# A two-layer graph kernel: the first three groups are turned before they are centred, and the second chunk of masks is taken positive part first

**Profile.** The page is one execution under the profiler, slowest core; times in us unless marked ns, Lnnn a source line. Parts: engine busy times, 40 slices in busy tenths (PEclk is TensorE's granted clock), DMA queues, the critical chain, the costliest instruction groups (busy, mean ns, idle before and its releaser), DMA issues.

```text
span 380.6 us, 8102 instructions
## 1 busy us (share of the span) xinstructions
PE 375.1 (99%) x3111; PEld 293.7 (77%) x3111; DVE 230.2 (60%) x739; ACT 196.5 (52%) x435; POOL 53.1 (14%) x97
## 2 busy tenths in 40 slices
PE   7999999999999999999999999999999999999996
PEld 7999999888888888888888888885445555454496
DVE  5989998998778778778768768757101110110112
ACT  4999796677677677686686686642201000000000
POOL 3821110032040030010120120111310000000000
PEclk9999999999999999999999999999999999999999
DMA  7799999809999679402967964000899950000000
GB/s 248 65 107 142 113 108 108 87 2 186 110 108 108 70 69 109 42 1 16 94 59 73 90 61 49 0 0 0 83 111 105 132 97 0 29 28 0 30 29 28
DMA packets 9567, 27.57 MB, mean 72 GB/s; under 512 B 1352, under 2 KB 2248, under 8 KB 9416
## 3 DMA queue, kind: packets, MB, share of 16 engines
q0 software_dynamic: 5760, 20.97, 54.5%
q1 hardware_dynamic: 3496, 6.24, 5.0%
q10 hardware_dynamic: 288, 0.07, 0.1%
HBM read 88.08 MB, written 2.11 MB: 237 GB/s over the span
## 4 chain that ended last, share of the span: by engine, by line
PE 97%; DMA 1%; ACT 1%; DVE 1%; issue 0%; SPq 0%; POOL 0%
PE acc L926 29%; PE aux L1003 29%; PE aux L929 26%; PE acc L986 2%; PE aux L858 2%; PE aux L823 2%; PE acc L934 2%; PE acc L932 2%; DMA x<-x_dram 1%; PE aux L865 1%; ACT M L380 1%; PE aux L849 1%; PE acc L954 0%; PE acc L945 0%; PE acc L871 0%; DVE st L516 0%
## 5 line engine op out<-in xcount | busy, mean ns | idle before, releaser
L926 PE MATMUL acc<-XAB,pos 128*128 128x258 f16 x1008 | 223.3, 273 | 0.1
L929 PE MATMUL aux<-XAB,neg 128*128 128x258 f16 x896 | 197.7, 272 | 0.0
L398 ACT ACTIVATE key<-s_row,bsj 128x512 fp8e4<-128x512 f32 x192 | 123.6, 718 | 29.2 <-DVE neg L633 28.9
L926 PEld LDWEIGHTS acc<-XAB,pos 128*128 128x128 fp8e4 x1008 | 97.7, 97 | 13.9 <-issue 1.7
L929 PEld LDWEIGHTS aux<-XAB,neg 128*128 128x128 fp8e4 x896 | 87.1, 97 | 11.4
L1003 PE MATMUL aux<-M,h 128*128 128x512 fp8e4 x384 | 83.9, 379 | 0.0
L1003 PEld LDWEIGHTS aux<-M,h 128*128 128x128 f16 x384 | 37.6, 98 | 44.0
L804 DVE TENSOR_TENSOR tt<-acc,b 128x128 f32<-128x128 f32 x32 | 7.3, 285 | 94.1 <-PE acc L986 94.1
L626 DVE TENSOR_TENSOR pos<-M,key 128x512 uint32<-128x512 uint32 x64 | 44.1, 690 | 23.7 <-PE aux L929 17.2
L495 ACT ACTIVATE uT<-aux 128x512 f32<-128x512 f32 (+2 forms) x10 | 5.1, 512 | 102.9 <-PE aux L1003 95.6
L633 DVE TENSOR_TENSOR neg<-M,pos 128x512 uint32<-128x512 uint32 x64 | 44.3, 692 | 2.2
(11 more groups left out here) (108 smaller groups left out, 291.0 us busy)
## 6 DMA issues: line engine op xcount, KB each, us to landing
M<-adj_dram POOLq DMA_DIRECT2D x32, 512.0 KB, 14.6
XAB<-adj_dram POOLq DMA_DIRECT2D x8, 512.0 KB, 20.0
x<-x_dram SPq DMA_DIRECT2D x8, 256.0 KB, 4.8
out_dram<-x SPq DMA_DIRECT2D x7, 256.0 KB, 2.0
s_row<-s_dram SPq DMA_DIRECT2D x1, 1280.0 KB, 8.8
s_row<-s_dram SPq DMA_DIRECT2D x1, 512.0 KB, 11.6
out_dram<-x SPq DMA_DIRECT2D x1, 128.0 KB, 1.8
out_dram<-x SPq DMA_DIRECT2D x2, 64.0 KB, 1.6
```

Source lines behind the costliest of these rows:

```text
L398: last = a(key[:, o + k * IG:o + (k + 1) * IG].bitcast(F8), s_row[:, g * IG:(g + 1) * IG], ACT.Relu, bias=bsj[:, j:j + 1], scale=BIG, satu ...
L926: mm(acc[b][:, 0:2 * W], dp, XA[:, j, :, :].rearrange("p k w -> p (k w)"), start=first, stop=end, skip_group_check=True)
L929: last = mm(aux[b][:, 0:2 * W], dn, XB[:, j, :, :].rearrange("p k w -> p (k w)"), start=first, stop=end, skip_group_check=True)
```

**Timings so far.**

| what | before |
|---|---|
| time, median of 3 | 382.48 us |
| time of the profiled execution | 382.43 us |
| its span | 380.6 us |
| PE busy | 375.1 us (99%) |
| DVE busy | 230.2 us (60%) |
| ACT busy | 196.5 us (52%) |
| PE busy, 0 to 10 us | 7.57 us |
| PE / DVE / ACT busy, 10 to 20 us | 10.00 / 9.89 / 9.97 us |
| PE / DVE busy, 30 to 50 us | 20.00 / 19.86 us |
| PE / DVE busy, 70 to 80 us | 9.90 / 9.46 us |
| DMA share, 50 to 60 us | 1.02 |
| share of PE in the chain that ended last | 97% |

**Reference program.**

```python
h = relu(layernorm(x)) @ W0.T
s_i, s_j = h @ a[:128], h @ a[128:]
e = leaky_relu(s_i[:, None] + s_j[None, :], 0.2)
x = x + softmax(where(adj > 0, e, -9e15), axis=1) @ h
h = relu(layernorm(x))
x = x + relu(((adj * adj) @ h) @ W1 + b1)
```

**Patch.** Groups 0 to 2 of x are transposed on TensorE as they land (turn_whole_x), and their negated means are added to the transposed tiles by a matrix multiply of the broadcast mean column with the identity (take_means); ScalarE applies the Relu while it copies the result out of PSUM (centred_turned), in place of 12 Relus over single tiles, one copy of its own and two copies on VectorE. The node sum on TensorE now covers tiles 12 to 31 only. For tiles 0 to 11 VectorE reduces the turned groups against a row of deviations that goes through DRAM and comes back broadcast, and adds the three results to the sum, after the masks of group 0; the one multiply that uses the sum moves behind group 0. Chunk 1, like chunk 0 before it, is multiplied for all positive masks first and then for the negative ones; in group 0 the low half of XA follows each high tile, the first mask is split ahead of Gs, and ScalarE makes one key of chunk 1 in place of two before the exponentials. The warm-up has 7 multiplies in place of 14.

```diff
-SUMS = (8, 16, NJ)
+SUMS = (16, 24, NJ)
 LATE = (NJ - NT * NB) // 4
 AHEAD = 3
-WARM = 14
+WARM = 7
...
-        hT = work[:, 0:NT * IG]
-        products = work[:, NT * IG:NT * IG + QB * F]
+        HELD = 2 * NT
+        hT = work[:, 0:HELD * IG]
+        products = work[:, HELD * IG:HELD * IG + QB * F]
+        rs_row = hc[:, 0:NT * IG]
...
+        def cols_bank(g):
+
+            return (aux[1], aux[2], acc[0])[g]
+
+        def turned_at(g):
+
+            return (g if g < HELD else g - NT) * IG
...
+                if k == 0:
+                    sp.wait_ge(rs_squared, 1)
+                    sp.wait_ge(row_here, 16)
+                    for q in range(P // 32):
+                        sp.dma_start(rows[q][0:NT * NB, :],
+                                     rs_squares[q * 32:q * 32 + NT * NB, :]).then_inc(rs_sent, 16)
+                    sp.wait_ge(rs_sent, 16 * (P // 32))
+                    sp.dma_start(rs_row[:, :],
+                                 s_dram[0:NT * NB * P].partition_broadcast(P)).then_inc(rs_here, 16)
...
-            for q in range(XQ):
-                act.wait_ge(nm_made, q + 1)
-                for j in range(q * QB, (q + 1) * QB):
+            def centre(g):
+                act.wait_ge(nm_made, g // 2 + 1)
+                for j in range(g * NB, (g + 1) * NB):
                     ins = a(hc[:, j * F:(j + 1) * F], x[:, j * F:(j + 1) * F], ACT.Relu, bias=nm[:, j:j + 1])
-                    if j % NB == NB - 1:
-                        ins.then_inc(hc_made, 1)
-                if q == 0:
-                    act.wait_ge(wa_summed, 1)
-                    a(wa[:, :], aux[3][:, 0:2 * F + 2], ACT.Copy).then_inc(wa_made, 1)
-                    act.wait_ge(ht_turned, 1)
-                    a(hT[:, 0:IG], acc[0][:, :], ACT.Copy).then_inc(ht_by_act, 1)
-                if q == 2:
-                    act.wait_ge(si_turned, 1)
-                    a(s_turned[0:NB, :], acc[3][0:NB, 0:P], ACT.Copy).then_inc(s_turned_made, 1)
+                ins.then_inc(hc_made, 1)
+
+            def centred_turned(g):
+                act.wait_ge(x_centred, g + 1)
+                a(hT[:, turned_at(g):turned_at(g) + IG], turned_bank(g)[:, :], ACT.Relu).then_inc(ht_by_act, 1)
+
+            act.wait_ge(wa_summed, 1)
+            a(wa[:, :], aux[3][:, 0:2 * F + 2], ACT.Copy).then_inc(wa_made, 1)
+            centred_turned(0)
+            centred_turned(1)
+            centre(3)
+            centred_turned(2)
+            centre(4)
+            centre(5)
+            act.wait_ge(si_turned, 1)
+            a(s_turned[0:NB, :], acc[3][0:NB, 0:P], ACT.Copy).then_inc(s_turned_made, 1)
+            centre(6)
+            centre(7)
...
+                    if m == 0 and j < NB - 1:
+                        last.then_inc(first_high, 1)
...
-            keys(0, 1, end=2)
+            keys(0, 1, end=1)
...
-            keys(0, 1, first=2)
+            keys(0, 1, first=1)
             for c in range(NCH - 1):
                 high_of_f(2 * c + 2)
                 high_of_f(2 * c + 3)
                 if c == 0:
-                    act.wait_ge(ht_turned, AHEAD + 1)
-                    act.wait_ge(projected, 1)
-                    a(hT[:, 0:IG], turned_bank(AHEAD)[:, :], ACT.Copy).then_inc(ht_by_act, 1)
+                    act.wait_ge(ht_turned, 1)
+                    a(hT[:, turned_at(AHEAD):turned_at(AHEAD) + IG], turned_bank(AHEAD)[:, :],
+                      ACT.Copy).then_inc(ht_by_act, 1)
...
             statistics(1)
             statistics(2)
-            turned_x(1)
             dve.wait_ge(cols_summed, 1)
             dve.wait_ge(x_devs, 1)
             dve.wait_ge(consts, 5)
             scores_of(0).then_inc(si_made, 1)
             statistics(3)
-            turned_x(2)
             dve.wait_ge(cols_summed, 2)
...
-                dve.wait_ge(xab_high, 2 * c + 2 if c else m + 1)
+                if m:
+                    dve.wait_ge(xab_high, 2 * c + 2 if c else m + 1)
                 for j in range(c * NB, (c + 1) * NB):
+                    if m == 0 and j < NB - 1:
+                        dve.wait_ge(first_high, j + 1)
+                    elif m == 0:
+                        dve.wait_ge(xab_high, 1)
...
+            split_pos(0, 0, 0)
             dve.wait_ge(rsc_made, 1)
             dve.wait_ge(f_made, 2)
             dv.tensor_tensor(Gs[:, :].rearrange("p (k j) -> p k j", k=2), Fs[:, :].rearrange("p (k j) -> p k j", k=2),
                             rsc[:, :].unsqueeze(1).to_broadcast([P, 2, NJ]), ALU.mult).then_inc(g_made, 1)
-            split_pos(0, 0, 0)
...
+            dv.transpose(rs_squares[:, :], rs[:, :]).then_inc(rs_squared, 1)
...
-            dve.wait_ge(lone_summed, 1)
-            dv.tensor_copy(lone[:, 0:F], aux[3][:, 0:F]).then_inc(lone_made, 1)
             dve.wait_ge(row_here, 16)
             keys(1, 0, NCH)
+            dve.wait_ge(rs_here, 16)
+            for g in range(NT):
+                if g:
+                    dve.wait_ge(nodes_scaled, g)
+                dv.tensor_tensor_reduce(out=tt[:, 0:IG], in0=hT[:, turned_at(g):turned_at(g) + IG],
+                                        in1=rs_row[:, g * IG:(g + 1) * IG], scale=1.0, scalar=0.0, op0=ALU.mult,
+                                        op1=ALU.add, accum_out=nsum[:, g:g + 1]).then_inc(nodes_scaled, 1)
+            dve.wait_ge(nodes_scaled, NT)
+            for g in range(NT):
+                dve.wait_ge(sum_here, g + 1)
+                dv.tensor_scalar(sumT[:, :], sumT[:, :], nsum[:, g:g + 1], None, ALU.add).then_inc(sum_here, 1)
...
+                if not paired:
+                    dve.wait_ge(lone_summed, 1)
+                    dv.tensor_copy(lone[:, 0:F], aux[3][:, 0:F]).then_inc(lone_made, 1)
...
-                              start=(j == 0), stop=(j == NJ - 1), skip_group_check=True)
+                              start=(j == NT * NB), stop=(j == NJ - 1), skip_group_check=True)
                 if hi == NJ:
                     last.then_inc(nodes_summed, 1)
+
+            def turn_whole_x(g):
+                pe.wait_ge(x_here[g], 16)
+                for b in range(NB):
+                    j = g * NB + b
+                    mm(turned_bank(g)[:, b * P:(b + 1) * P], x[:, j * F:(j + 1) * F], ident[:, :],
+                       start=(b == 0), stop=False, is_transpose=True, skip_group_check=True)
+
+            def take_means(g):
+                pe.wait_ge(nm_made, g // 2 + 1)
+                for b in range(NB):
+                    j = g * NB + b
+                    last = mm(turned_bank(g)[:, b * P:(b + 1) * P], nm[:, j:j + 1].to_broadcast([P, P]), ident[:, :],
+                              start=False, stop=(b == NB - 1), skip_group_check=True)
+                last.then_inc(x_centred, 1)
 
             pe.wait_ge(consts, 2)
             for _ in range(WARM):
                 mm(aux[1][:, 0:P], ones[:, :], ones[:, :], start=True, stop=True, skip_group_check=True)
+            pe.wait_ge(ident_made, 1)
+            for g in range(NT):
+                turn_whole_x(g)
...
-            turn_x(0)
-            turn_x(1)
+            take_means(0)
+            take_means(1)
             pe.wait_ge(wa_made, 1)
             pe.wait_ge(ht_by_act, 1)
             cols(0)
+            take_means(2)
+            pe.wait_ge(ht_by_act, 2)
+            cols(1)
             pe.wait_ge(w0t_here, 16)
             project_x(0)
-            turn_x(2)
             pe.wait_ge(si_made, 1)
             nc.tensor.transpose(acc[3][0:NB, 0:P], s_cols[:, 0:NB], ident[:, :]).then_inc(si_turned, 1)
-            pe.wait_ge(ht_by_dve, 1)
-            cols(1)
-            pe.wait_ge(x_devs, 1)
-            sum_nodes(0, SUMS[0])
+            pe.wait_ge(ht_by_act, 3)
+            cols(2)
+            pe.wait_ge(hc_made, 1)
+            pe.wait_ge(x_devs, 2)
+            sum_nodes(NT * NB, SUMS[0])
             pe.wait_ge(s_turned_made, 1)
             first_row()
             project_x(1)
-            pe.wait_ge(ht_by_dve, 2)
-            pe.wait_ge(cols_read, 1)
-            cols(2)
-            pe.wait_ge(x_devs, 2)
+            pe.wait_ge(x_devs, 3)
+            pe.wait_ge(hc_made, 3)
             sum_nodes(SUMS[0], SUMS[1])
 
             pe.wait_ge(smax_made, 1)
             mm(aux[2][:, 0:P], ones[:, :], tt[:, 0:P], start=True, stop=True,
                skip_group_check=True).then_inc(smax_spread, 1)
-            pe.wait_ge(hc_made, NG)
+            pe.wait_ge(hc_made, NG - NT)
             pe.wait_ge(x_devs, XQ)
             sum_nodes(SUMS[1], SUMS[2])
-            turn_x(AHEAD)
             pe.wait_ge(less_max, 1)
             project_x(2)
+            turn_x(AHEAD)
...
+                    if isinstance(t, int) and t == NCH and b == NB - 1:
+                        pe.wait_ge(lone_made, 1)
...
-            def first_chunk():
+            def parted_chunk(c):
+                o = (c % 2) * CH
                 pe.wait_ge(f_cols, 1)
-                pe.wait_ge(pos_made, 1)
-                pe.wait_ge(xab_made, 1)
```

(90 more changed lines are left out.)

**Predicted.** TensorE, busy 99% of the span, was taken to bound the kernel. From 382.5 us, 2.8 us saved in the head and 0.8 us given back made 380.5 us, range 379.2 to 382.2 us.

**Outcome.** The edit cost 1.3% of the run time.

The changed kernel took 387.88 us, median of 4 runs (387.56 to 389.56), where 380.5 us was predicted; the kernel before took 382.6 us in the same comparison. The ratio is 1.0127, 95% interval 1.0078 to 1.0175: 1.3% slower. In the comparison of the experiments the kernel before ran at a granted clock under 1.0 in 13 of its 25 runs (up to 392.58 us), so the text compares with the median of the 12 others, 382.6 us, beside the ratios.

The account below looks back on a forecast made before the run.

Parts of the forecast that it names:

- Given back behind group 0: At the turn to group 1, VectorE's added reductions and additions make the first mask late; TensorE waits about 0.8 us.
- the way to the other side: VectorE never regains 3 us and the deviations' row lands late; TensorE waits 4 us, 383.7 us; chance of slower 0.09.
- VectorE's work itself: Behind group 0's masks, three reductions over 512 columns and three additions on VectorE, estimated at 3 us.
- The first chunk starts 2.8 us earlier: Head: TensorE could reach the first chunk about 3.3 us earlier; with VectorE's savings, it starts some 2.8 us earlier.
- The first scores: Head: with x turned as it lands, the first scores on TensorE, at 9.97 us before, come 1 us earlier.
- the eight Relus: Head: before the change, eight Relus, 2.44 us, were said to precede the first turned group.
- The savings of TensorE and VectorE: Head: TensorE 1 us and 2.3 us; VectorE two copies of 0.67 us and another 1 us from the low half.
- The parted chunk 1 keeps the gain: Group 0: chunk 1, multiplied in parted order, keeps the first chunk's 2.8 us earlier start.

**Why the prediction was wrong.**

The main cause: the row of deviations, which VectorE needs for its part of the node sum, goes to DRAM and back only behind the trip of the row of scores. VectorE waits 3.58 us for it, TensorE stands still with it and then runs at half clock. With all of VectorE's work in place and the trip of that row moved ahead in the queue, beside the load of the row of scores, the kernel took 382.1 us in place of 387.9 us; the kernel before takes 382.6 us. A copy of the changed kernel with a longer warm-up, measured on the same chip as that run, took 388.6 us.

- **Given back behind group 0: 0.8 us, with no term for the trip of the row.** This step failed. The sum priced VectorE's three reductions and three additions and let the row be there in time; a late row stood only in the way to the other side. Measured: store at 38.73 us, load at 47.89 us, landing at 59.39 us, VectorE's wait 3.58 us, and TensorE idle for 2.21 and 2.08 us, not 0.8 us. The chain could have been priced from the kernel before: there the row of scores was stored from 20.11 us on and its load issued at 29.14 us, and that load took 11.6 us, so it landed near 41 us. A second store and load of the same lengths, one after the other, end near 61 us, an estimate from these times; VectorE asks for the row at 55.8 us.
- **VectorE's work itself.** This size was right: estimated at 3 us, it took 3.04 us. Its price was near the 0.8 us: with the node sum of tiles 0 to 11 left out altogether the kernel took 380.9 us, with the sum and the earlier trip 382.1 us. These 1.2 us hold a wait of 0.72 us for the row as well, so the work alone costs at most that.
- **The way to the other side: TensorE waits 4 us, 383.7 us.** The wait was right in kind and size, 4.29 us of idle time. The time was too small for two reasons. It left out the clock: the multiplies of groups 1 to 7 took 200.9 us and not 198.1 us, since the granted clock was 0.50 from about 64.3 us, within the second idle stretch, to 71.1 us. With filler multiplies in these stretches the same groups took 198.0 us and the kernel 386.0 us. And it counted on 2.8 us from the head, of which 0.3 us were left at the end of group 0. The Trainium skill, "TensorE: Matmul & The Clock Gate", section "HAM oscillation — how this bites in real kernels", describes a kernel whose multiplies stand still for DMA and start again at the low clock; this trace agrees, with 0.42 us in place of 0.27 us for one multiply.
- **The first chunk starts 2.8 us earlier.** Mis-sized. In the changed kernel it starts 0.92 us earlier, in part for a stretch of half clock near 17 to 20 us whose origin is open; in three traces of variants without that stretch, 1.7 to 2.2 us earlier (23.38, 23.29 and 22.84 for 25.04 us). The first scores were to come 1 us earlier and came 0.56 us earlier (0.2 to 0.8 us in the three others). Of the eight Relus counted ahead of the first turned group, only four stood ahead of its turning, which starts at 8.06 us before; its copy, at 9.25 us, stood behind all eight. The savings of TensorE and VectorE were summed, and ScalarE, which was as full (9.97 of 10 us), was left out. It starts later than before, at 7.67 us and not at 6.64 us, as it waits for TensorE's multiplies of the weights, and then waits for the turned means. So it ends centring, and reads the row of scores out, when it did before (ScalarE's timeline after, then before):

```profile
7.67 0.39 ACT L411 ACTIVATE wa<-aux 128x258 f32<-128x258 f32 x1 [4.75 <-PE aux L903]
...
17.01 0.57 ACT L469 ACTIVATE s_row<-acc 128x512 f32<-128x512 f32 x1
```

```profile
16.90 0.57 ACT L436 ACTIVATE s_row<-acc 128x512 f32<-128x512 f32 x1
```

Its keys, copies and exponentials, then VectorE's low half, stand on the chain up to the first chunk. That ScalarE sets this start is read from the chains of two traces (without the sum, and with the filler multiplies); no run tests it alone.
- **The parted chunk 1 keeps the gain.** It did not keep all of it: from the first chunk to the last projection of group 0 the kernel before takes 23.68 us, the changed kernel 24.27 us and the one without the sum 24.27 us. Which of the changes in group 0 costs these 0.6 us is not shown.

What remained of the gain is real: with the node sum of tiles 0 to 11 left out, the kernel took 380.9 us, 1.7 us under the 382.6 us of before.

**What to carry to other kernels.**

Price a new round trip through DRAM as a chain from its first possible issue to its last landing, behind whatever holds its queue, and set that time against the moment of use. The bytes alone would mislead: here four pieces of 1.5 KB took 7.97 us. Where TensorE, running at full clock, gets a new stall of several microseconds, add what it loses at the low clock afterwards: here 2.8 us beside a start that came 4.4 us later, in a copy with a longer warm-up 1.3 us beside 4.9 us. And where three engines are full, a saving on two of them is worth what the third lets through.

**What was not expected of the hardware.**

- Idle stretches of TensorE of 2.21 and 2.08 us, with 0.49 us of multiplies between them, brought about 6.8 us at the 1.2 GHz level (near 64.3 to 71.1 us). With stretches of 2.37 and 2.08 us, in the copy with the longer warm-up, it was about 3.4 us. A single stretch of 1.64 us, with the row's trip moved ahead, left the clock at 2.4 GHz.
- The kernel before, whose own trace is at full clock throughout, had a granted clock of 0.973 to 0.996 in 13 of 25 runs, and took up to 392.58 us in these. Where in the kernel that happens was not traced.
- The store of the deviations, four small pieces of 1.5 KB each, took 7.97 us behind the load of the row of scores, and some 13 us beside it (its last issue ended at 30.66 us, the load behind it was issued at 44.09 us), with the DMA engines full in both (DMA share 1.02 to 1.04 from 40 to 48 us, and 0.91 to 1.07 from 30 to 44 us).
